# Bias rows out of the matmuls, and the softmax division one head later, in a two-layer transformer on 8 cores

### What is the reference?

```python
# layer 0 attention
sim = jnp.einsum('bhid,bjd->bhij', q, k)
attn = jax.nn.softmax(sim.astype(jnp.float32), axis=-1).astype(x.dtype)
out = jnp.einsum('bhij,bjd->bhid', attn, v)
...
# layer 0 feed-forward
base = jnp.einsum('bsd,fd->bsf', x, wi_W) + wi_b
inter = jax.nn.relu(base + lora)
...
# layer 1 experts
gate_up = jnp.einsum('nd,ejd->nej', x, gate_up_proj) + gate_up_proj_bias
gate, up = jnp.split(gate_up, 2, axis=-1)
gate = jnp.minimum(gate, SWIGLU_LIMIT)
up = jnp.clip(up, -SWIGLU_LIMIT, SWIGLU_LIMIT)
act = (up + 1.0) * gate * jax.nn.sigmoid(SWIGLU_ALPHA * gate)
out = jnp.einsum('nei,edi->ned', act, down_proj) + down_proj_bias
```

### Which lines change?

Three bias additions leave TensorE: for the feed-forward's first matmul and for the experts' gate and up halves, the matmul of a row of ones with the bias is dropped, and the bias enters as a per-partition operand of the instruction that reads the result. The biases are laid out by partition (128 x 32, float32); per expert, two small VectorE operations form 7 - b and b + 1 after the load. In attention, the end of head h is emitted after the second pair of key tiles of head h + 1; the last head of a pass ends as before.

```diff
+    def epilogue(h, pvd):
         pva = pA[h % 2]
         qoff = h * 512
         E.w("v", "TT", pvd)
+        E.w("v", "VV", st.get("rrec_free", 0))
         vr = E.v(lambda e, pva=pva: e.reciprocal(A["rrec"][64:65, 0:512],
                                                  pva[64:65, 0:512]), "VV")
         E.w("t", "VV", vr)
...
         st["bc_free_vv"] = gfv[h % 2]
+        st["rrec_free"] = vr
+
+    pending = None
+    for h in range(NH):
...
+            emit_pv(h, kp, kp % 3, evs[kp])
+            if kp == 1 and pending is not None:
+                epilogue(*pending)
+                pending = None
+        pending = (h, lps[(NP - 1) % 3])
+    epilogue(*pending)
...
-            tbp = E.t(lambda e, p=p, pg=pg: e.matmul(
-                pg[:, 0:512], Bd["wib_sb"][0:1, p * 128:(p + 1) * 128],
-                ones_bf[0:1, 0:512],
                 start=False, stop=True, skip_group_check=True), "TT")
...
-                func=AF.Relu), "SS")
+                func=AF.Relu, bias=Bd["wib_sb"][:, p:p + 1]), "SS")
...
         gub_lw = E.dma("LW", "g", lambda e, ei=ei: e.dma_start(
-            out=Dd["gub_sb"][:], in_=io["gub"][0:1, ei * 2 * GI:(ei + 1) * 2 * GI]))
+            out=Dd["gub_sb"][:], in_=io["gub"][ei, :, :]))
+        E.wt("v", gub_lw)
+        E.w("v", "VV", gup1_free)
+        E.v(lambda e: e.tensor_scalar(out=Dd["g7mb"][:], in0=Dd["gub_sb"][:, 0:16],
+                                      scalar1=-1.0, scalar2=7.0,
+                                      op0=OP.mult, op1=OP.add))
+        gub_vv = E.v(lambda e: e.tensor_scalar_add(Dd["gup1"][:],
+                                                   Dd["gub_sb"][:, 16:32], 1.0), "VV")
...
-                        E.t(lambda e, j=j, pg_ap=pg_ap: e.matmul(
-                            pg_ap, Dd["gub_sb"][0:1, j * 128:(j + 1) * 128],
-                            ones_bf[0:1, 0:512], start=False, stop=True,
-                            skip_group_check=True))
...
-                        tgu = E.t(lambda e, j=j, pu_ap=pu_ap: e.matmul(
-                            pu_ap, Dd["gub_sb"][0:1, GI + j * 128:GI + (j + 1) * 128],
-                            ones_bf[0:1, 0:512], start=False, stop=True,
-                            skip_group_check=True), "TT")
...
-                            func=AF.Relu, scale=-1.0, bias=7.0), "SS")
+                            func=AF.Relu, scale=-1.0,
+                            bias=Dd["g7mb"][:, j:j + 1]), "SS")
...
-                            scalar1=1.0, scalar2=8.0, op0=OP.add, op1=OP.min), "VV")
+                            scalar1=Dd["gup1"][:, j:j + 1], scalar2=8.0,
+                            op0=OP.add, op1=OP.min), "VV")
```

More of the change, by code:

```diff
@@ L205, in build_nc @@
     din("gwT", [128, 8 * NE]); din("gbv", [1, NE])
-    din("wib", [1, FF]); din("wob", [1, D])
+    din("wib", [128, 32]); din("wob", [1, D])
     din("wiT", [8, 128, 8 * 512]); din("woT", [8, 128, 4 * D])
@@ L210, in build_nc @@
     din("rwT", [128, 8 * NE]); din("rbv", [1, NE])
-    din("guT", [NE, 16, 128, 2048]); din("gub", [1, NE * 2 * GI])
+    din("guT", [NE, 16, 128, 2048]); din("gub", [NE, 128, 32])
     din("dnT", [NE, 128, 16 * D]); din("dnb", [1, NE * D])
@@ L351, in build_nc @@
                     lbT_sb=sbb("lbT_sb", [32, FF], BF16),
-                    wib_sb=sbb("wib_sb", [1, FF], BF16),
+                    wib_sb=sbb("wib_sb", [128, 32], F32),
                     wob_sb=sbb("wob_sb", [1, D], BF16),
@@ L413, in build_nc @@
                     rb_sb=sbd("rb_sb", [1, NE], F32),
-                    gub_sb=sbd("gub_sb", [1, 2 * GI], BF16),
+                    gub_sb=sbd("gub_sb", [128, 32], F32),
+                    g7mb=sbd("g7mb", [128, 16], F32),
+                    gup1=sbd("gup1", [128, 16], F32),
                     dnb_st=sbd("dnb_st", [1, D], F32),
@@ L749, in emit_pv @@
         return r
-    for h in range(NH):
-        g = h
+    def epilogue(h, pvd):
         pva = pA[h % 2]
         qoff = h * 512
[L755 to L772, removed]
         E.w("v", "TT", pvd)
+        E.w("v", "VV", st.get("rrec_free", 0))
         vr = E.v(lambda e, pva=pva: e.reciprocal(A["rrec"][64:65, 0:512],
@@ L791, in phA_attn @@
         st["bc_free_vv"] = gfv[h % 2]
+        st["rrec_free"] = vr
+    pending = None
+    for h in range(NH):
+        pva = pA[h % 2]
+        E.w("t", "VV", gfv[h % 2])
+        if h < 2:
+            E.w("t", "SS", st["q_evac_ss"][0])
+            E.w("t", "SS", st["q_evac_ss"][1])
+        if qq == 0 and h == 0:
+            E.w("t", "SS", st["cb_ss"])
+        if qq > 0 and h == 0:
+            E.w("t", "TT", st["oa_gate_tt"])
+        qks = {}
+        evs = {}
+        qks[0] = emit_qk(h, 0, 0)
+        evs[0] = emit_exp(qks[0], 0, 0)
+        for kp in range(NP):
+            if kp + 1 < NP:
+                qks[kp + 1] = emit_qk(h, kp + 1, (kp + 1) % 2)
+                evs[kp + 1] = emit_exp(qks[kp + 1], (kp + 1) % 2, (kp + 1) % 3)
+            emit_pv(h, kp, kp % 3, evs[kp])
[4 more added lines that the diff above has]
+    epilogue(*pending)
     st["oa_done_vv"] = C["VV"].n
@@ L969, in phaseB @@
                     start=(c8 == 0), stop=False, skip_group_check=True))
-            E.t(lambda e, p=p, pg=pg: e.matmul(
+            tbp = E.t(lambda e, p=p, pg=pg: e.matmul(
                 pg[:, 0:512], Bd["lbT_sb"][0:32, p * 128:(p + 1) * 128],
                 Bd["rselT"][0:32, 0:512],
-                start=False, stop=False, skip_group_check=True))
-            tbp = E.t(lambda e, p=p, pg=pg: e.matmul(
-                pg[:, 0:512], Bd["wib_sb"][0:1, p * 128:(p + 1) * 128],
-                ones_bf[0:1, 0:512],
                 start=False, stop=True, skip_group_check=True), "TT")
@@ L1372, in phaseD @@
     dnb_cons = 0
+    gub_free_ss = 0
+    gub_free_vv = 0
+    gup1_free = 0
     gu_lw = {}
@@ L1379, in phaseD @@
         E.w("g", "TT", gub_cons_tt)
+        E.w("g", "SS", gub_free_ss)
+        E.w("g", "VV", gub_free_vv)
         gub_lw = E.dma("LW", "g", lambda e, ei=ei: e.dma_start(
-            out=Dd["gub_sb"][:], in_=io["gub"][0:1, ei * 2 * GI:(ei + 1) * 2 * GI]))
+            out=Dd["gub_sb"][:], in_=io["gub"][ei, :, :]))
[6 more added lines that the diff above has]
+                                                   Dd["gub_sb"][:, 16:32], 1.0), "VV")
         E.w("y", "VV", dnb_cons)
@@ L1405, in phaseD @@
                         if it == 0:
-                            E.wt("t", gub_lw)
+                            E.w("t", "VV", gub_vv)
                             E.w("t", "VV", st_vv)
@@ L1413, in phaseD @@
                                 Dd["x3T"][:, c8 * HALF + xoff:c8 * HALF + xoff + 512],
-                                start=(c8 == 0), stop=False, skip_group_check=True))
-                        E.t(lambda e, j=j, pg_ap=pg_ap: e.matmul(
-                            pg_ap, Dd["gub_sb"][0:1, j * 128:(j + 1) * 128],
-                            ones_bf[0:1, 0:512], start=False, stop=True,
-                            skip_group_check=True))
+                                start=(c8 == 0), stop=(c8 == 7), skip_group_check=True))
+                        tgu = 0
                         for c8 in range(8):
-                            E.t(lambda e, c8=c8, gid=gid, pu_ap=pu_ap, xoff=xoff: e.matmul(
+                            r = E.t(lambda e, c8=c8, gid=gid, pu_ap=pu_ap, xoff=xoff: e.matmul(
                                 pu_ap,
@@ L1423, in phaseD @@
                                 Dd["x3T"][:, c8 * HALF + xoff:c8 * HALF + xoff + 512],
-                                start=(c8 == 0), stop=False, skip_group_check=True))
-                        tgu = E.t(lambda e, j=j, pu_ap=pu_ap: e.matmul(
-                            pu_ap, Dd["gub_sb"][0:1, GI + j * 128:GI + (j + 1) * 128],
-                            ones_bf[0:1, 0:512], start=False, stop=True,
-                            skip_group_check=True), "TT")
+                                start=(c8 == 0), stop=(c8 == 7), skip_group_check=True),
+                                "TT" if c8 == 7 else None)
+                            tgu = r or tgu
                         if blk == 1:
@@ L1433, in phaseD @@
                         E.w("s", "VV", act_vv[par])
-                        sr7 = E.s(lambda e, so=so, pg_ap=pg_ap: e.activation(
+                        sr7 = E.s(lambda e, so=so, pg_ap=pg_ap, j=j: e.activation(
                             out=Dd["r7"][:, so:so + 512], in_=pg_ap,
-                            func=AF.Relu, scale=-1.0, bias=7.0), "SS")
+                            func=AF.Relu, scale=-1.0,
+                            bias=Dd["g7mb"][:, j:j + 1]), "SS")
                         E.w("s", "SS", sr7)
@@ L1447, in phaseD @@
                         E.w("v", "VV", vt1)
-                        vuc = E.v(lambda e, so=so, pu_ap=pu_ap: e.tensor_scalar(
+                        vuc = E.v(lambda e, so=so, pu_ap=pu_ap, j=j: e.tensor_scalar(
                             out=Dd["r7"][:, so:so + 512], in0=pu_ap,
```

(10 more changed lines are left out.)

### Where does the old version spend its time?

The page is one execution under the profiler, slowest core; times in us unless marked ns, Lnnn a source line. Parts: engine busy times, 40 slices in busy tenths (PEclk is TensorE's granted clock), DMA queues, the critical chain, the costliest instruction groups (busy, mean ns, idle before and its releaser), DMA issues.

```text
span 8879.0 us, 70120 instructions; the slowest of 8 cores (8728.2 to 8879.0 us)
## 1 busy us (share of the span) xinstructions
PE 6732.2 (76%) x23387; PEld 2149.9 (24%) x23387; DVE 2485.0 (28%) x5323; ACT 2228.4 (25%) x3440; POOL 249.6 (3%) x428
## 2 busy tenths in 40 slices
PE   2488778868868886666611079898989898989897
PEld 2111111111111112222200033333333333333332
DVE  5311211020130111111044743333333332323334
ACT  1244344424424431110011121111111111111111
POOL 0000000000000000000000000000000000000000
PEclk9755555555555557777755579999999988888998
DMA  2100000010000005555700122323232322222222
GB/s 68 29 0 0 10 10 0 0 19 0 0 10 10 0 0 87 95 92 96 129 6 0 24 34 38 58 38 60 36 60 36 60 36 48 34 48 37 54 43 62
DMA packets 61642, 326.14 MB, mean 37 GB/s; under 512 B 7218, under 2 KB 7490, under 8 KB 46544
## 3 DMA queue, kind: packets, MB, share of 16 engines
q0 software_dynamic: 54400, 296.42, 19.1%
q1 hardware_dynamic: 6896, 25.23, 0.8%
HBM read 609.63 MB, written 8.39 MB: 70 GB/s over the span
## 4 chain that ended last, share of the span: by engine, by line
PE 72%; DVE 12%; DMA 6%; ACT 5%; issue 4%; POOL 0%; DVEq 0%; ACTq 0%; POOLq 0%; SPq 0%
PE pA L1410 11%; PE pA L743 11%; PE pB L1470 11%; PE pB L721 10%; PE pA L1420 6%; PE pB L1420 5%; DMA wobuf<-woT 3%; PE pB L821 2%; DVE rrec L774 2%; PE pA L964 2%; PE pB L1015 2%; DMA wgu<-guT 2%; PE pA L1415 2%; ACT pTs L732 2%; PE pA L778 1%
## 5 line engine op out<-in xcount | busy, mean ns | idle before, releaser
L732 ACT ACTIVATE pTs<-pB,cbias 128x1024 bf16<-128x1024 f32 x1024 | 1133.0, 1113 | 1145.8 <-PE pB L721 1145.7
L1410 PE MATMUL pA<-x3T,wgu 128*128 128x512 bf16 x4096 | 1026.4, 396 | 225.7 <-DMA wgu<-guT 204.6
L743 PE MATMUL pA<-pTs,vones 128*65 128x512 bf16 x2048 | 1084.0, 632 | 71.0 <-ACT pTs L732 71.0
L721 PE MATMUL pB<-qhT,kT 64*128 64x512 bf16 x2048 | 1042.2, 617 | 0.6 <-ACT cbias L704 0.4
L1434 ACT ACTIVATE r7D<-pA 128x512 f32<-128x512 f32 x512 | 305.7, 597 | 2886.2 <-PE pA L1425 2080.0
L1470 PE MATMUL pB<-dnTsb,actT 128*128 128x512 bf16 x4096 | 965.3, 397 | 69.4 <-DVE actT L1454 69.4
L774 DVE RECIPROCAL rrec<-pA 1x512 f32<-1x512 f32 x64 | 214.7, 3355 | 2062.8 <-PE pA L743 2062.8
L1443 DVE SCALAR_TENSOR_TENSOR t1D<-r7D,sgD 128x512 f32<-128x512 f32 x512 | 354.4, 692 | 1392.0 <-ACT sgD L1438 1392.0
L1470 PEld LDWEIGHTS pB<-dnTsb,actT 128*128 128x128 bf16 x4096 | 403.9, 101 | 620.0 <-issue 256.1
L1410 PEld LDWEIGHTS pA<-x3T,wgu 128*128 128x128 bf16 x4096 | 368.5, 100 | 744.0 <-issue 461.5
L1420 PE MATMUL pA<-x3T,wgu 128*128 128x512 bf16 x2048 | 509.5, 394 | 0.0
(11 more groups left out here) (235 smaller groups left out, 4299.2 us busy)
## 6 DMA issues: line engine op xcount, KB each, us to landing
wgu<-guT POOLq DMA_DIRECT2D x256, 512.0 KB, 5.2
wobuf<-woT POOLq DMA_DIRECT2D x64, 1024.0 KB, 9.9
wibuf<-wiT POOLq DMA_DIRECT2D x32, 1024.0 KB, 9.4
dnTsb<-dnT POOLq DMA_DIRECT2D x8, 4096.0 KB, 25.6
w<-w POOLq DMA_DIRECT2D x5, 2048.0 KB, 16.4
wbuf<-wq POOLq DMA_DIRECT2D x4, 2048.0 KB, 14.6
resid<-xb SPq DMA_DIRECT2D x4, 2048.0 KB
xst<-xb SPq DMA_DIRECT2D x16, 512.0 KB
```

What stands on the lines that cost most here:

```text
L721: r = E.t(lambda e, kc=kc, sub=sub, slot=slot, qoff=qoff: e.matmul(pB[slot][:, sub * 512:(sub + 1) * 512], A["kT"][0:64, kc * 128:(kc + 1) ...
L732: les[slot] = E.s(lambda e, slot=slot, pslot=pslot: e.activation(out=A["pTs"][:, pslot * 1024:(pslot + 1) * 1024], in_=pB[slot][:, 0:1024] ...
L743: r = E.t(lambda e, kc=kc, sub=sub, pslot=pslot, pva=pva: e.matmul(pva[0:65, 0:512], A["vones"][:, kc * 65:kc * 65 + 65], A["pTs"][:, pslo ...
L1410: E.t(lambda e, c8=c8, gid=gid, pg_ap=pg_ap, xoff=xoff: e.matmul(pg_ap, Dd["wgu"][gid % 2][:, c8 * 128:(c8 + 1) * 128], Dd["x3T"][:, c8 * ...
```

### How fast was the old version?

| what | value |
|---|---|
| median of two timed runs | 8978.26 us (8775.99 and 9180.53) |
| the profiled execution, its time | 8880.51 us |
| span of the slowest core in it | 8879.0 us |
| TensorE busy | 6732.2 us, 76% of the span |
| VectorE, ScalarE busy | 2485.0 and 2228.4 us |
| score and value matmuls of attention, L721 and L743 | x2048 each, 1042.2 and 1084.0 us busy |
| TensorE's granted clock from 1200 to 1800 us, within attention | 0.50 |
| reciprocal, L774 | x64, mean 3355 ns |
| TensorE's idle time ahead of L778 | 237.9 us, ended by the reciprocal |
| bias matmuls of the experts, L1415 and L1425 | x512 each, 203.6 and 202.2 us busy |
| bias matmul of the feed-forward, L974 | x128, 49.2 us busy |
| idle ahead of L1410, ended by weights' DMA | 204.6 us, in 7 waits |

### What did the forecast say?

TensorE was taken to set the end nearly everywhere the change acts; 223 + 290 + 35 = 548 us off 8,828 us gives 8,280, stated as 8,290 us, with 8,090 to 8,520 in 8 cases of 10.

### Did it help?

The edit saved 7.3% of the run time.

| | kernel before | kernel after |
|---|---|---|
| median of the timed runs | 8845.24 us (10 runs) | 8205.84 us (12 runs) |
| quickest run | 8756.72 us | 8131.88 us |
| profiled execution, its time | 8880.51 us | 8220.35 us |
| span of the slowest core in it | 8879.0 us | 8218.8 us |

The ratio is 0.9273, 95% interval 0.9222 to 0.9325: faster.

What follows compares the result with a forecast made beforehand.

Steps and rivals of the forecast that it cites:

- the experts' term: In the experts' gate and up halves, dropping 1,024 bias matmuls was to save 245 to 328 us, taken as 290.
- the feed-forward's: In the feed-forward of layer 0, dropping 128 bias matmuls at about 0.3 us each was to save some 35 us.
- Attention: Between heads, TensorE's 3.71 us wait for the reciprocal was to be hidden at 60 of 64 heads, saving 223 us.
- the price of a bias matmul: In the experts, one bias matmul was taken to cost between 0.24 us (mean pace) and 0.32 us.
- this chain wouldn't take over: In the experts, ScalarE and VectorE, same operations and under 40% busy, were not to become the limit behind TensorE.
- The rival: In the experts, denser work lowers the granted clock from about 0.91 to 0.75, adding some 620 us, ending near 8,900; slower 0.02.

Runs made afterwards that it cites:

- run 394: Not a label: 394 is the us by which the quickest run fell with only the experts' bias matmuls taken out of the kernel before; ratio 0.9579.

### Why the prediction held, and which term was mis-sized

The forecast was 8,290 us and faster by over 2%; measured were 8205.84 us and a ratio of 0.9273, in the range and on the right side. The main cause of the gain is that TensorE, which sets the end, was relieved in two places: taking the experts' one-row bias matmuls out brings the larger part (alone: ratio 0.9579, the quickest run 394 us lower), and hiding the wait for the reciprocal the rest (alone: ratio 0.9769, 228 us lower). Together that is 622 us; the quickest runs of the kernels before and after are 625 us apart. (By the ratios the two together make 0.936 and the whole 0.927; their intervals just meet.) The forecast gain was 548 us: the experts' term was some 104 us too small, the feed-forward's some 20 us too large, and the range was wide enough for both.

**Attention: right, in size too.** The argument was that 60 heads lose a pause of 3.71 us, 223 us, and that nothing else takes its place. In the traces attention ended 220.2 us earlier, a head's period fell from 37.87 to 34.15 us, and the deferral by itself gave 228 us between quickest runs (some 203 us by its ratio, with an interval of 173 to 232). The granted clock was 0.50 (1.2 GHz) there before and after: from 1200 to 1700 us TensorE was busy for 437 us before and 481 after, at the same clock.

**Experts: the right mechanism, mis-sized.** The step that failed is the price of a bias matmul: 290 us were forecast for 1,024 of them, and 394 were measured. The prediction took the 0.32 us from the bias matmul's start to the next one's as the upper bound and the mean pace, 0.24 us, as the lower, and summed 290 us. But a one-row matmul between 128-row ones also delays its own start: 0.32 us after the matmul ahead of it, where 128-row matmuls follow each other in 0.216 us. Two changes of the row count at 0.10 us each, and a matmul of 0.22, make 0.42 us, visible as nine matmuls in 2.15 us before and eight in 1.73 after. Over the whole trace the medians are as regular: on core 2 of the kernel before 0.216 us from 128 rows to 128, 0.312 from 128 to one and 0.318 from one to 128. Two runs show that it is the change that costs. With the bias matmuls kept, but widened to 128 rows by zeros, a block of 18 matmuls took 3.89 instead of 4.30 us and the kernel 0.9807 of the time before. With the one-row matmuls kept, but placed in pairs, the block took 4.10 us and the kernel 0.9901.

Where the 0.10 us go can be read from the weight loads. Between 128-row matmuls a load starts one matmul ahead of its own, here in the kernel after:

```profile
6162.34 1.61 PEld L1436 LDWEIGHTS pB<-x3T,wgu 128*128 128x128 bf16 x8
6162.55 1.89 PE L1436 MATMUL pB<-x3T,wgu 128*128 128x512 bf16 x8
```

At a change of the row count it starts together with its own, here in the kernel before, for the matmuls at 6405.30 (L1415) and 6405.62 (L1420):

```profile
6405.30 0.09 PEld L1415 LDWEIGHTS pA<-ones_bf,gub_sb 1*128 1x128 bf16 x1 [0.42 <-issue]
6405.61 1.41 PEld L1420 LDWEIGHTS pB<-x3T,wgu 128*128 128x128 bf16 x8 [0.23 <-issue]
```

With the bias matmul widened to 128 rows, its load was ahead again (6301.74 for a matmul at 6301.96). So is that of the feed-forward's one-row matmul in the kernel before, which follows one of 32 rows and starts without the extra 0.10 us (3448.46 for a matmul at 3448.67). A load takes 98 ns, as much as a change costs, so the traces point to a load that is not hidden there. That is a reading: no run changed the load alone, and why it comes late stays open.

The Trainium skill, "TensorE: Matmul & The Clock Gate", section "Back-to-back issue gap", gives 518 cycles at 2.4 GHz for 512 columns, 0.216 us, as the gap of matmuls by themselves, and some 131 ns for a sustained stream of weight loads and matmuls. The 0.216 us between 128-row matmuls, each with a weight load, agree with the first figure and not with the second. The Trainium skill, on the same page, section "Part 3: Packing small matmuls — row/col tiling", says under "What overlaps and what doesn't" that weight loads overlap with running matmuls only where the row group differs. A little above, the same section also has a load pulled ahead where it goes to a background weight buffer, which no run here shows. The traces read the opposite of the first rule: loads start during the matmul ahead where the rows stay at 128, and come late where they change from 128 to one or back. The measurement decides.

**Not all of the price came back.** At 0.42 us, 1,024 matmuls would be some 430 us; 394 were measured with them alone gone. Counted on core 2 of the traces before and after, a block took 4.34 and 3.59 us on the average from its start to the next one's, 0.75 us less and not 0.84, which is some 385 us for 512 blocks. The trace of the kernel after shows where time is lost: a block on TensorE is now as short as the chain that frees its accumulators. Its timeline, TensorE, ScalarE and VectorE:

```profile
6160.83 1.89 PE L1429 MATMUL pA<-x3T,wgu 128*128 128x512 bf16 x8
6161.14 0.69 ACT L1448 ACTIVATE r7D<-pA,g7mb 128x512 f32<-128x512 f32 x1 [98.85 <-PE pA L1436]
6161.92 0.63 ACT L1453 ACTIVATE sgD<-r7D 128x512 f32<-128x512 f32 x1
...
6162.66 0.69 DVE L1458 SCALAR_TENSOR_TENSOR t1D<-r7D,sgD 128x512 f32<-128x512 f32 x1 [9.31 <-ACT sgD L1453]
6163.46 0.75 DVE L1463 TENSOR_SCALAR r7D<-pA,gup 128x512 f32<-128x512 f32 x1
...
6164.36 1.89 PE L1429 MATMUL pA<-x3T,wgu 128*128 128x512 bf16 x8
```

The block that begins at 6164.36 may start only when L1463 has read the accumulators of the block that ended about 6160.8; that is done at 6164.21, and the block starts 0.15 us later, 3.53 us after the one ahead. Sixteen matmuls at 0.216 us would be 3.45. Most blocks alternate between 3.53 and 3.45 us, and some start later still. The prediction said that this chain wouldn't take over, because its engines are busy under 40% and do the same operations as before. Their busy share is low, but the chain's length, some 3.4 us, is what counts, and it has gone from hidden to just touching. And ScalarE's first step became longer with the bias read per partition, 688 ns instead of the 597 of the kernel before:

```profile
L1434 ACT ACTIVATE r7D<-pA 128x512 f32<-128x512 f32 x512 | 305.7, 597 | 2886.2 <-PE pA L1425 2080.0
```

By these figures, as an estimate, the chain would without the extra 0.09 us end in time for a block of 3.45 us. No run shortened the chain alone, so its share of the loss is read and not tested.

**Feed-forward: over-sized.** The forecast was 35 us (128 x 0.3 is 38); on the two profiled cores the stage shrank by 12.6 us. There the bias matmul followed one of 32 rows, and without it the 32-row matmul still stands before the 128-row ones, so no late start went away with it: the timeline of the kernel before has 0.22 us from the 32-row matmul to it.

```profile
3448.45 0.38 PE L970 MATMUL pA<-rselT,lbT_sb 32*128 32x512 bf16 x1
3448.67 0.38 PE L974 MATMUL pA<-ones_bf,wib_sb 1*128 1x512 bf16 x1
3448.98 1.90 PE L964 MATMUL pA<-x1T,wibuf 128*128 128x512 bf16 x8
```

That is 128 x 0.22 = 28 us, and on these two cores the wait for this stage's weights was 23.2 us and not 7.1, which makes up the rest. That wait differs between cores, and no run took this part out alone.

**The rival did not come.** The feared fall of the granted clock to 0.75 in denser expert work isn't there: over the whole expert stage the eight cores were granted 0.91 to 0.95 in the trace before and 0.91 to 0.95 in the trace after.

### What carries over to other kernels?

Price a small matmul by what the stream looks like without it, not by the time from its start to the next start: here a one-row matmul among 128-row ones cost 0.42 us, twice a full one, and half of that was the two changes of row count, from 128 to one and back. If such matmuls can't go, put them side by side (0.10 us saved for each change that goes away) or pad them to the neighbours' rows (0.20 us each here). And before counting on the whole gain, compare the new length of the loop on the busy engine with the length of the chain that frees its buffers, not with the busy share of the engines in that chain.

### What did the runs show of the hardware that was not expected?

A matmul with 128 times the multiplications was cheaper than the one-row one: 0.22 against 0.42 us in the same place, and 192 us over the kernel between quickest runs. One row after 32 rows, or after one row, costs nothing extra (0.22 and 0.23 us); it is between 128 rows and 1 or 32 rows, either way, that the start comes some 0.10 us late. A similar lateness can be read in attention at half the clock, where 64-row score matmuls follow each other at 0.43 us but each pair of them, or of the 128-row value matmuls, takes 0.96 to 0.99 us to the start of the other kind; that one was read from the trace and not tested.
